# Two attentions whose head sums are gathered a step later, and a second FFN whose weight halves move between engines

### Which function is being tuned?

```python
def _L0_xattn_ref(...):
    ...
    attn = softmax(s1, axis=-1) - lam * softmax(s2, axis=-1)
    out = jnp.einsum('bhqk,bhkd->bhqd', attn, v)
    rms = jnp.sqrt(jnp.mean(out * out, axis=-1, keepdims=True) + EPS)
    out = out / rms * rms_scale
    ...
def _L1_xattn_ref(q, k, v, mask, W_q, W_k, W_v, W_o):
    ...
    scores = jnp.einsum('bhqd,bhkd->bhqk', qh, kh) / np.sqrt(DK)
    scores = jnp.where(mask == 0, jnp.float32(-1000000000.0), scores)
    attn = jax.nn.softmax(scores, axis=-1)
    out = jnp.einsum('bhqk,bhkd->bhqd', attn, vh)
    ...
    return out @ W_o.T
def _L1_ffn_ref(x, w1, b1, w2, b2):          # E = 8 experts, T = 256 tokens each
    tokens = x.reshape(E, T, D)
    h = jnp.einsum('etd,edf->etf', tokens, w1) + b1[:, None, :]
    h = jax.nn.gelu(h)
    y = jnp.einsum('etf,efd->etd', h, w2) + b2[:, None, :]
    return y.reshape(B, S, D)
x = x + tanh(g_xattn[0]) * _L0_xattn_ref(_layernorm(x), ctx, ctx, ...)
x = x + tanh(g_ffn[0]) * _L0_ffn_ref(_layernorm(x), ...)
x = x + tanh(g_xattn[1]) * _L1_xattn_ref(_layernorm(x), ctx, ctx, ...)
x = x + tanh(g_ffn[1]) * _L1_ffn_ref(_layernorm(x), ...)
```

### Which lines change?

In both attentions the gather of four heads' sums on VectorE moves from step 4g+8, at that step's end, to step 4g+9, after that step's maxima. In the first attention the layer norm's moments and its root come a few steps earlier. In the second attention V's projection and the output's change places in the order of the spare bank. In the second FFN ScalarE makes the upper halves, two pieces behind each GELU; VectorE takes two of the eight lower halves of an expert, GpSimd keeps six; and the down blocks of odd experts use two other PSUM banks. The constants, the semaphore list and GpSimd's one changed counter are left out of the diff.

```diff
@@ -33,7 +33,7 @@
 def differential(nc, A, mem):
 
     UNITS = B * H
-    COPY, WEIGH, LEAVE, SPREAD = 3, 7, 7, 8
+    COPY, WEIGH, LEAVE, SPREAD, GATHER = 3, 7, 7, 8, 9
     TAIL = 30
     STACKED = 12 * 16
     with ExitStack() as ctx:
@@ -256,7 +256,7 @@
                                                 ALU.pow).then_inc(rms_ready, 1)
                 if i == 10 and b + 2 < B:
                     split_ctx(b + 2)
-                if i == 15 and b + 2 < B:
+                if i == 12 and b + 2 < B:
                     root(b + 2)
 
         @block.tensor
@@ -460,6 +460,14 @@
                                                scalar=scale, in1=f32(dst[:, 0]), op0=ALU.mult, op1=ALU.subtract)\
                     .then_inc(emptied, 1)
 
+            def gather(g):
+                dve.wait_ge(group_turned, g + 1)
+                heads = slice(4 * g % H, 4 * g % H + 4)
+                nc.vector.tensor_tensor(O[:, :, heads, :],
+                                        psO[:, S:S + ST * P].rearrange("p (q h d) -> p q h d", q=ST, d=32)[:, :, :, 0:DH],
+                                        rec[:, heads, 0, :].rearrange("p h q -> p q h").unsqueeze(3)
+                                        .to_broadcast([P, ST, 4, DH]), ALU.mult).then_inc(group_done, 1)
+
             def recip(u):
                 dve.wait_ge(exp_ready, u + 1)
                 nc.vector.reciprocal(rec[:, u % H], sums[:, u % 4]).then_inc(rec_ready, 1)
@@ -493,11 +501,13 @@
                             recip(u - 1)
                 elif u == UNITS:
                     recip(u - 1)
+                if (u - GATHER) % 4 == 0 and 0 <= u - GATHER < UNITS:
+                    gather((u - GATHER) // 4)
                 for name, k in tasks(u - 1):
                     task(name, k, psM)
                 if i == 0 and b + 1 < B:
                     normalise(b + 1)
-                if i == 14 and b + 2 < B:
+                if i == 9 and b + 2 < B:
                     moments(b + 2)
                 for n in norms(u, 1):
                     heads = slice(n % 2 * HALF, n % 2 * HALF + HALF)
@@ -517,14 +527,6 @@
                     wait(dve, head_summed, v // 4 - 1)
                     nc.vector.tensor_copy(PT[:, v % 8].rearrange("p a b -> p (a b)"), psT[v % 2][:])\
                         .then_inc(probsT_ready, 1)
-                if (u - SPREAD) % 4 == 0 and 0 <= u - SPREAD < UNITS:
-                    g = (u - SPREAD) // 4
-                    dve.wait_ge(group_turned, g + 1)
-                    heads = slice(4 * g % H, 4 * g % H + 4)
-                    nc.vector.tensor_tensor(O[:, :, heads, :],
-                                            psO[:, S:S + ST * P].rearrange("p (q h d) -> p q h d", q=ST, d=32)[:, :, :, 0:DH],
-                                            rec[:, heads, 0, :].rearrange("p h q -> p q h").unsqueeze(3)
-                                            .to_broadcast([P, ST, 4, DH]), ALU.mult).then_inc(group_done, 1)
 
 
 def routed_ffn(nc, A, mem):
@@ -1206,6 +1208,7 @@
         psT = [ps(f"turned{a}") for a in range(2)]
         psO, psM = ps("summed"), ps("spare")
         psK, psQ = ps("first_k"), ps("first_q")
+        psY = [psT, [psK, psQ]]
 
         loaded = {n: sem(f"{n}_loaded") for n in ("k", "q", "v", "o", "ctx", "mask", "b1", "b2")}
         w_high, w_split = sem("w_high"), sem("w_split")
@@ -1236,7 +1239,7 @@
         SPARE = []
         for b in range(B + 1):
             SPARE += [(n, k, 16 * b + i) for i, n, k in (
-                (0, "K", b + 1), (2, "xT", b + 1), (4, "Q", b + 1), (6, "oT", b - 1), (8, "out", b - 1), (10, "V", b + 1))
+                (0, "K", b + 1), (2, "xT", b + 1), (4, "Q", b + 1), (6, "V", b + 1), (8, "oT", b - 1), (10, "out", b - 1))
                 if 0 <= k < B]
             if b == B - 1:
                 SPARE += [("f", 0, 16 * b + 12), ("f", 1, 16 * b + 14)]
@@ -1279,6 +1282,15 @@
                 eng.wait_ge(h_filled if which == 1 else down_part, PAIRS * (e - 2) + p + 1)
             elif e == 1:
                 eng.wait_ge(scores_ready, UNITS)
+
+        def wait_piece(eng, e, n):
+
+            if n % 4 == 3 and e:
+                eng.wait_ge(e_split[1], 2 * (e - 1) + n // 4 + 1)
+            elif e:
+                eng.wait_ge(e_split[0], 8 + 6 * (e - 1) + n // 4 * 3 + n % 4 + 1)
+            else:
+                eng.wait_ge(e_split[0], n + 1)
 
         def tasks(u):
             return [(n, k) for n, k, at in SPARE if at == u]
@@ -1358,14 +1370,15 @@
                 if b + 2 < B:
                     load_ctx(b + 2)
                 if b == 3:
-                    sp.wait_ge(e_split, 8)
+                    wait_piece(sp, 0, 7)
                     load_expert(1)
             sp.wait_ge(head_summed, UNITS // 4)
             load_expert(2)
             out_v = A["out"].rearrange("(b q p) d -> b p q d", p=P, q=ST)
             for e in range(E):
                 if e + 3 < E:
-                    sp.wait_ge(e_split, 8 * (e + 2))
+                    for n in (6, 7):
+                        wait_piece(sp, e + 1, n)
                     load_expert(e + 3)
                 sp.wait_ge(y_added, e + 1)
                 sp.dma_start(out_v[e], X[:, 2 * e:2 * e + 2, :]).then_inc(saved, 16)
@@ -1436,7 +1449,7 @@
                     add_b2(e)
             for e in range(E):
                 for n in range(8):
-                    if e + 1 < E:
+                    if e + 1 < E and n % 4 != 3:
                         lower(e + 1, n)
                     if n == 5 and e + 2 < E:
                         ffn_root(e + 2)
@@ -1542,15 +1555,15 @@
             def down(e, p):
                 g = PAIRS * e + p
                 pe.wait_ge(h_split, g + 1)
-                pe.wait_ge(e_split, 8 * e + PLACES.index((2, p)) + 1)
+                wait_piece(pe, e, PLACES.index((2, p)))
                 if p == 0:
                     wait_probs(pe, UNITS - 1)
-                    wait(pe, y_added, e)
+                    wait(pe, y_added, e - 1)
                 for q in range(ST):
                     for n, (a, b) in enumerate(PARTS):
                         for t in range(2):
                             f = 2 * p + t
-                            last = nc.tensor.matmul(psT[q][:, 0:D], hidden[:, a, f, q * P:(q + 1) * P], W2[e % 2][:, b, f],
+                            last = nc.tensor.matmul(psY[e % 2][q][:, 0:D], hidden[:, a, f, q * P:(q + 1) * P], W2[e % 2][:, b, f],
                                                     start=(p == 0 and n == 0 and t == 0),
                                                     stop=(p == PAIRS - 1 and n == 2 and t == 1))
                 last.then_inc(down_part, 1)
@@ -1643,9 +1656,18 @@
                 wait(act, down_part, g - PAIRS + 1)
                 nc.scalar.activation(hidden[:, 0, 2 * p:2 * p + 2], gelu[:, g % 2], ACT.Copy).then_inc(h_high, 1)
 
+            def upper_piece(e, n):
+                raw, hi, _ = pieces(e, n)
+                act.wait_ge(raw_loaded[raw_of(e)], 32 * raw_count(e))
+                wait_place(act, e, n)
+                nc.scalar.activation(hi, raw, ACT.Copy).then_inc(e_high, 1)
+
             def piece(name, e, p):
                 if name == "up":
                     gated(e, p)
+                    if e + 1 < E:
+                        upper_piece(e + 1, 2 * p)
+                        upper_piece(e + 1, 2 * p + 1)
                 if name == "turn":
                     task("f", e, psM)
 
@@ -1757,18 +1779,17 @@
                 nc.vector.tensor_tensor(hidden[:, 1, 2 * p:2 * p + 2], gelu[:, g % 2], f32(hidden[:, 0, 2 * p:2 * p + 2]),
                                         ALU.subtract).then_inc(h_split, 1)
 
-            def upper(e, n):
-                raw, hi, _ = pieces(e, n)
-                dve.wait_ge(raw_loaded[raw_of(e)], 32 * raw_count(e))
-                wait_place(dve, e, n)
-                nc.vector.tensor_copy(hi, raw).then_inc(e_high, 1)
+            def lower_piece(e, n):
+                raw, hi, lo = pieces(e, n)
+                dve.wait_ge(e_high, 8 * e + n + 1)
+                nc.vector.tensor_tensor(lo, raw, f32(hi), ALU.subtract).then_inc(e_split[1], 1)
 
             def add(e):
                 dve.wait_ge(down_part, PAIRS * (e + 1))
                 dve.wait_ge(b2_added, e + 1)
                 for q in range(ST):
                     row = X[:, 2 * e + q, :]
-                    last = nc.vector.scalar_tensor_tensor(out=row, in0=psT[q][:, 0:D], scalar=gates[:, 3:4], in1=row,
+                    last = nc.vector.scalar_tensor_tensor(out=row, in0=psY[e % 2][q][:, 0:D], scalar=gates[:, 3:4], in1=row,
                                                           op0=ALU.mult, op1=ALU.add)
                 last.then_inc(y_added, 1)
 
@@ -1779,9 +1800,8 @@
                     add(e)
                 if name == "up":
                     lower_half(e, p)
-                    if e + 1 < E:
-                        upper(e + 1, 2 * p)
-                        upper(e + 1, 2 * p + 1)
```

(12 more changed lines are left out.)

### Where does the old version spend its time?

One profiled execution on the slowest core, in us unless ns is written; L12 is line 12 of the kernel. 1 busy time (PEld: TensorE's weight loads), 2 busy tenths in 40 slices (PEclk: granted clock), 3 DMA queues, 4 the chain that ended last, 5 costly groups with the idle time before them and its releaser, 6 DMA issues. The chain is left out here.

```text
span 1144.8 us, 21434 instructions
## 1 busy us (share of the span) xinstructions
PE 954.0 (83%) x6695; PEld 747.5 (65%) x6695; DVE 772.8 (68%) x2672; ACT 626.3 (55%) x1823; POOL 504.5 (44%) x730
## 2 busy tenths in 40 slices
PE   3789888898897648899899998358989888898787
PEld 3567777776775436688666667346666666577777
DVE  3799999998998645555322226547766766778885
ACT  2688888888887414322233332147666766654333
POOL 1376677677767551067100017424200000158995
PEclk9699999999998759999899999579999999999999
DMA  9898788868866059012122213393336443024340
GB/s 211 203 188 160 187 170 162 187 161 174 171 171 149 1 196 315 1 51 97 46 88 88 88 60 97 103 204 58 56 48 138 66 65 56 2 74 159 101 155 28
DMA packets 106094, 135.53 MB, mean 118 GB/s; under 512 B 10176, under 2 KB 79744, under 8 KB 105856
## 3 DMA queue, kind: packets, MB, share of 16 engines
q1 hardware_dynamic: 96208, 119.35, 45.7%
q0 software_dynamic: 3072, 8.39, 2.3%
q10 hardware_dynamic: 6704, 6.43, 1.6%
HBM read 79.87 MB, written 16.52 MB: 84 GB/s over the span
## 5 line engine op out<-in xcount | busy, mean ns | idle before, releaser
L410 ACT ACTIVATE d_Z<-d_Z,d_negmax 128x256 f32<-128x256 f32 x512 | 253.7, 498 | 51.6 <-DVE d_negmax L489 51.5
L489 DVE CUSTOM_DVE_ANT_0 d_Z<-d_scores,d_bias 128x256 f32<-128x256 f32 x512 | 191.7, 413 | 0.2 <-PE d_scores L312 0.2
L237 POOL TENSOR_SCALAR d_second<-d_Z,d_coef,minus_lambda 128x256 f32<-128x256 f32 x256 | 143.0, 568 | 31.1 <-PE d_turned L324 21.4
L1664 ACT ACTIVATE p_Z<-p_Z,p_negmax 128x256 f32<-128x256 f32 x256 | 114.5, 499 | 43.0 <-DVE p_negmax L1809 42.9
L322 PE MATMUL d_turned<-ident,d_Z 128*128 128x128 f32 x512 | 133.8, 299 | 1.6 <-POOL d_second L237 1.6
L324 PE MATMUL d_turned<-ident,d_second 128*128 128x128 f32 x512 | 126.7, 285 | 0.0
L312 PE MATMUL d_scores<-d_k_st,d_q_st 48*128 48x256 f32 x512 | 68.4, 349 | 47.4 <-DVE d_negmax L489 39.1
L1809 DVE CUSTOM_DVE_ANT_0 p_Z<-p_scores,p_bias 128x256 f32<-128x256 f32 x256 | 96.2, 417 | 16.0 <-PE p_scores L1497 16.0
L1507 PE MATMUL p_turned<-ident,p_Z 128*128 128x128 f32 x512 | 84.4, 288 | 20.7 <-ACT p_Z L1664 19.3
L762 PE MATMUL r_up<-r_xT,r_Wup 128*128 128x512 f32 x384 | 93.9, 402 | 5.8 <-POOL r_Wdown L679 5.2
L712 POOL DMA_INDIRECT r_each_up<-r_answers,r_spot_i x32 | 33.0, 1030 | 144.7 <-issue 144.4
(11 more groups left out here) (256 smaller groups left out, 2126.4 us busy)
## 6 DMA issues: line engine op xcount, KB each, us to landing
d_bias<-in_mask_full SPq DMA_DIRECT2D x64, 512.0 KB, 6.1
d_k_st<-d_k_src SPq DMA_DIRECT2D x96, 128.0 KB, 5.6
d_q_st<-d_q_src SPq DMA_DIRECT2D x96, 128.0 KB, 6.8
p_wide<-p_source SPq DMA_DIRECT2D x96, 128.0 KB, 4.6
p_own_raw<-in_L_ffn_w SPq DMA_DIRECT2D x10, 1024.0 KB, 7.8
p_PT<-in_L_ffn_w SPq DMA_DIRECT2D x6, 1024.0 KB, 6.5
r_slots<-r_zeros SPq DMA_DIRECT2D x1, 4992.0 KB, 18.5
r_rows<-r_slots SPq DMA_DIRECT2D x39, 128.0 KB, 2.0
```

Of the source, the lines that this page charges most:

```text
L237: last = nc.gpsimd.tensor_scalar(second[:, v % 2, q, :], Z[:, v % 4, 1, q, :], coef[:, v % 4, q:q + 1], mem["minus_lambda"][:, v % H:v % H ...
L410: last = nc.scalar.activation(Z[:, u % 4, m, q, :], Z[:, u % 4, m, q, :], ACT.Exp, bias=negmax[:, u % 4, m, q:q + 1], scale=-1.0, accum_ou ...
L489: nc.vector.tensor_tensor_reduce(Z[:, u % 4, m, q, :], psS[u % 2][m][:, q * S:(q + 1) * S], bias[:, u % MASKS, q, :], -1.0, FLT_MAX, ALU.a ...
L1664: last = nc.scalar.activation(Z[:, u % 4, q, :], Z[:, u % 4, q, :], ACT.Exp, bias=negmax[:, u % 4, q:q + 1], scale=-1.0)
```

### How long did it take before?

| | us |
|---|---|
| median of 3 runs | 1151.68 (1149.7 to 1161.96) |
| profiled execution | 1146.54 |
| its span in the trace | 1144.8 |
| busy: TensorE / VectorE / ScalarE / GpSimd | 954.0 / 772.8 / 626.3 / 504.5 |
| mean granted TensorE clock | 0.927 of full speed |

### Did it help?

Faster: a run takes 7.4% less time than it did.

The kernel after takes 1069.8 us (median of 4 runs, 1069.4 to 1070.46), beside 1154.45 us before (4 runs, 1149.7 to 1161.96). The ratio is 0.926, 95% interval 0.921 to 0.932: 7.4% faster, and under the low end of the forecast range.

What follows compares the result with a forecast made beforehand. VectorE and TensorE hold each other in the first attention, TensorE paces the second, GpSimd's lower halves fill most of the second FFN's expert time; 13 + 13 + 18 = 44 us off 1151.7 gives 1108 us, range 1085 to 1132.

Steps and rivals of the forecast that it cites:

- 13 us for the gather: First attention: VectorE's 17.1 us wait for turned sums, 19.5 us scaled to 32 groups, about two thirds saved, 13 us.
- The second attention: 13 us: TensorE sets the pace; its 12.5 us wait for exponentials, scaled to 20 us, about two thirds saved by the gather.
- The second FFN: 18 us: Two fewer GpSimd lower halves save 3.1 us an expert, 21 us over seven; 18 us kept for tighter weight waits.
- The two banks: Second FFN: two spare banks remove the wait for the addition, inside the same expert period, so no separate gain.
- The tighter wait for weights: Second FFN: waiting for weights from memory becomes tighter, so 18 us is kept of 21 us.
- The strongest way to the other side: ScalarE's upper halves delay GELUs, FFN keeps 17 us an expert; gather delays turned probabilities, 0.3 us per 64 groups: about 1171 us.

Runs made afterwards that it cites:

- the small moves alone: The new kernel with the gather of both attentions put back to the end of step 4g+8, all else kept: 1120.73 us, ratio 0.973 to the kernel before.
- the three other variants that kept both: New kernel with the FFN's halves back, 1090.13 us; with all eight lower halves on GpSimd, upper on ScalarE, 1079.63 us; with old banks back, 1072.34 us.

### Why was the prediction wrong?

The forecast was 1108 us (1085 to 1132); it took 1069.8. The direction and the three places were right, the size was not: 44 us expected, 76 between the profiled spans and 85 between the medians.

The main cause of the outcome is the later gather of the head sums on VectorE, in both attentions. With the gather alone moved, the kernel took 42.6 us less than before (1109.69 beside 1152.33); with it alone put back, the new kernel took 1120.73 us and not 1069.8, 50.9 more. The forecast had 26 us for it. In the first attention it needed the earlier moments and root beside it: with these and the order of V and the output put back, the kernel took 1087.57 us, 17.8 more. The second cause is the new split of the FFN's weight halves: with VectorE making all upper and GpSimd all lower halves again, the kernel took 1090.13 us, 20.3 more.

**The first attention: 13 us for the gather, got 25.4, but not by that cause alone.** The step took two thirds of VectorE's 19.5 us of waiting for sums, and left out the moments and the root, though the diff moves them. Between profiled executions the gather alone brought 3.7 us (349.5 to 345.8), the small moves alone 5.0 (344.5), both 25.4 (324.1). The gains of one alone are no firmer than before's spread of 12 us or more; that taking either away from the new kernel costs this stage 20.4 and 21.0 us is firm, as in the three other variants that kept both it took 323.0 to 324.1 us. With the gather alone VectorE's 15.7 us of waiting for the sums became 6.7 us more of waiting for turned probabilities and 5.2 for the RMS; it still waited 7.6 us for the root. At each turn of a batch TensorE still paused 2.04 us (2.24 before), and its granted clock fell behind that, to 0.53 in one window of 2 us. With both changes the pauses up to 310 us were 1.2 to 1.4 us long and had no fall behind them; two falls were left at the end of the stage. TensorE did as many matmuls in 12.7 us less of busy time and was idle 12.3 us less. So the failed step is the price of one wait by itself, two thirds of it, with the moments and the root put at nothing and nothing for TensorE's busy time. What the runs showed in its place: VectorE had four kinds of wait in one ring (30.4 us in sum before, 26.6 with the gather alone, 25.1 with the small moves alone, 7.1 with both), and one that was left made the others longer; and half of the gain was TensorE's clock, which the sum had no term for.

**The second attention: 13 us, got 25.8.** The mechanism was right: the gather alone brought the stage from 250.9 to 222.8 us. The term was mis-sized. It took only TensorE's wait for exponentials in a part of the stage, and left out the scores' wait for the maxima, which has the same cause. Over the whole stage before, TensorE's waits were (in total, times, longest):

```profile
PE p_turned L1507 <- ACT p_Z L1664: 19.3, 31, 0.6
PE p_scores L1497 <- DVE p_negmax L1809: 9.2, 31, 0.5
```

They make 28.5 us for 31 groups. With the gather alone moved they shrank to 1.4 us and the stage took 28.1 us less. The two figures are near each other partly by chance: from the first to the last maxima TensorE's idle time fell by 22.2 us (31.1 to 8.9), since some short waits came in their place, and its busy time by 5.7 us (219.7 to 214.0) with the same 1696 matmuls, as the clock was 0.99 and not 0.97. So the failed step is the size of the wait, 20 us scaled and cut by a third, where 28.5 us went away, and again nothing for the clock. The exchange of V and the output, which the forecast did not price, cost 2.2 us (225.1 with it, 222.9 without).

**The second FFN: 18 us, got 22.7.** The place was right, and the sum came near by luck: two errors met. The forecast put all of it on two of GpSimd's eight subtractions, 3.1 us an expert; an expert went from 17.0 to 13.46 us. But taking the two off was worth 8.1 us of the stage (110.0 to 101.9, with the upper halves on ScalarE), and moving the upper halves from VectorE to ScalarE was worth 12.0 (122.0 to 110.0), which the forecast gave nothing: it saw only that ScalarE had room. The chain that ended last could have warned of it. In the very expert whose 17.0 us were read off, it held two of GpSimd's subtractions, and not all eight as in two experts ahead of it, and these two stood behind a slow copy of VectorE's:

```profile
1089.33 1.52 DVE p_wide L1764
1090.91 3.10 POOL p_wide L1411 x2
```

Much of the rest went over TensorE, whose block of twelve matmuls at the start of that expert took 2.90 us, at a granted clock of 0.56, and not 1.44. That was not priced either; in this stage the mean clock rose from 0.95 to 1.00. In the kernel with VectorE making all upper halves and GpSimd all lower ones again, VectorE's copies into one of the weight buffers show how uneven they were (shortest, median, longest, ns):

```profile
L1783 DVE CAST p_own<-p_PT x24: 414/1508/1529, 973.8 to 1053.5; 128x512 fp32r<-128x512 f32 x24
```

And with ScalarE in that place and the same eight subtractions on GpSimd:

```profile
L1658 ACT ACTIVATE p_own<-p_PT x24: 612/616/632, 973.8 to 1042.2; 128x512 fp32r<-128x512 f32 x24
```

One shape took between 414 and 1529 ns, so something beside it held VectorE up: most copies took as long as one of GpSimd's subtractions (median 1487 ns), while ScalarE's took 616 ns each time. "SBUF — State Buffer" of the Trainium skill, section "Who interferes with whom", says that VectorE shares one pair of its ports with GpSimd and that copies can run in modes which use that pair; whoever issues first then holds it for the whole instruction and the other waits, and ScalarE never waits there. The trace agrees: beside GpSimd VectorE's copies took 1508 ns in the median, ScalarE's into the same buffer at most 632 ns, and six of GpSimd's subtractions took 8.48 us without VectorE's copies and 9.09 us with them.

**The two banks** were put inside the same period and given nothing: with all else as in the new kernel that was right, with the old banks the stage took 102.5 and not 101.9 us. **The tighter wait for weights** was put at 3 us of the 21. It did not come: ScalarE waited 0.5 us for weights in one buffer and 0.3 us in the other. **The strongest way to the other side**, 1171 us, did not come either: ScalarE's halves fitted, and no attention was longer with the later gather.

**What stays open.** Of the 85 us between the medians, about 8 are the distance of before's median from its profiled execution; no trace shows in which stage they lie, so the first attention may have gained more than 25.4 us, from the gather alone too. The 3.3 us between the attentions, with the granted clock of the first FFN at 0.99 and not 0.97, were not taken apart. Moments and root were only tried together, so which of them the first attention needs is not shown; that the root's wait starts the pause is read from the timeline, and the fall of the clock was never changed apart from the pauses. Of the second FFN's 22.7 us, the parts that were tried give 20.1 (122.0 to 101.9); the other 2.6 lie between the kernel before and the one with the halves back, which differ in the banks and in all that runs ahead. Whether two fewer subtractions on GpSimd would be worth more with VectorE's copies still beside them was not run.

### What carries over to other kernels?

Where two engines hold each other in a ring of steps, list all the waits of the one that sets the pace and ask which of them a change leaves. One that is left can make the others longer and swallow the gain: here 4 and 5 us alone, 25 together, between profiled executions. Where instructions of one shape last between 414 and 1529 ns, as here, look for the engine beside them that holds them up; moving them to another engine was worth 12.0 us of a stage of 122.0. And ask of a pause of TensorE that comes back what clock follows it: in the first attention the busy time that came back with the clock was as large as the idle time. Last, compare the profiled execution with the median before adding up its stages: here they were 8 us apart.

### What did the runs show of the hardware that was not expected?

- One late engine cost the clock as well. Before, TensorE paused 2.23 to 2.24 us where a batch turns, with the gather alone moved 2.04 us, and the granted clock fell behind each of these pauses, to 0.62 and 0.53 in two windows of 2 us. With the moments and the root earlier too the pauses were 1.21 to 1.42 us up to 310 us, and the clock stayed at 1.00. Later in that stage it fell behind one pause of 2.09 and one of 1.32 us. With as many matmuls, TensorE's busy time in the first attention was 312.05 us with the gather alone and 297.52 us in the kernel after.
- GpSimd's b2 addition, two instructions, took 2.49 us while VectorE copied weights beside it, and 1.81 to 1.96 us with those copies on ScalarE. In the kernel after GpSimd's subtractions still took 1.56 us on average, where the kernel without VectorE's two lower halves had 1.45 to 1.49 us: two subtractions on VectorE slow the six that are left, but are worth 8.1 us of the stage all the same.
